# A graph network's two long scans: sums in single pieces around each lift, rows dealt by VectorE's load, squares and first casts on ScalarE

## The edit

It does four things in each of the two long stretches.

1. The sums are dealt in single pieces instead of units of five. A slot's pieces stand partly ahead of the lift (none where TensorE has a product of operands, up to 2 where it transposes operands, else up to 4) and the rest behind it. A slot with a product has 4 pieces in all, the others more.
2. The product of a block's operands moves from the end of TensorE's slot to before its pieces, the transposes from the end to before the lift, and the combination on VectorE from three slots after the front to four.
3. Every slot scans 2 rows between VectorE's top and low halves. The others are dealt behind the low half by a table of estimated costs, so that slots with splits, squares, fronts or combinations have fewer.
4. ScalarE makes the square, the first bf16 cast of the rows and the first bf16 cast of the squares, for all five groups ahead of its part of the stretch. VectorE keeps both subtractions and the second cast.

```diff
+for _s in range(PIECE0, PIECE_END):
+    _fronts = list(FRONT_SLOT.values())
+    _uses, _turns = _s - 2 in _fronts, _s - 1 in _fronts
+    _wide = PIECE_END - _s
+    _n = min(len(_left), 4 if _uses else -(-(len(_left) - 4 * _wide * NT // 80) * 80 // (_wide * (80 - NT))))
+    _n = len(_left) if _s == PIECE_END - 1 else max(_n, min(4, len(_left)))
+    _ahead = 0 if _uses else min(_n // 2, 2 if _turns else 4)
+    for _k in range(_n):
+        _b, _a = _left.pop(0)
+        (AHEAD if _k < _ahead else BEHIND)[_s].append((_b, _a))
...
-SCANNED = [range(s * REST // NSLOT, (s + 1) * REST // NSLOT) for s in range(NSLOT)]
...
+_cost = [1.2 * (_s in SPLIT_SLOT or _s in SQUARE_SLOT) * 3 + 0.8 * (_s in AT_FRONT) + 1.05 * (_s - BACK in AT_FRONT)
+         for _s in range(NSLOT)]
+ROWS_AHEAD = [2 if _s < ROWS_TO else 0 for _s in range(NSLOT)]
+ROWS_BEHIND = [0] * NSLOT
+while sum(ROWS_AHEAD) + sum(ROWS_BEHIND) < REST:
+    _s = min(range(ROWS_TO), key=lambda s: (_cost[s] + 0.52 * ROWS_BEHIND[s] - 0.3 * (s >= 78), s))
+    ROWS_BEHIND[_s] += 1
...
+            def cast_rows(l):
+                for g in range(NG):
+                    at = slice(g * GT, (g + 1) * GT)
+                    act.wait_ge(rows_ready, NG * l + g + 1)
+                    nc.scalar.copy(XS[0:NB, at, 0, 0:F], Y[0:NB, at])
+                    nc.scalar.activation(STD[:, at], Y[:, at], ACT.Square).then_inc(first_casts, 1)
+                    act.wait_ge(first_casts, 2 * (NG * l + g) + 1)
+                    nc.scalar.copy(XS[0:NB, at, 0, F:2 * F], STD[0:NB, at]).then_inc(first_casts, 1)
...
                 dense_pre(f"pre{l}")
+                cast_rows(l)
                 main_scan(l)
...
                     fold(s)
-                    for b, q in UNITS[s][:1]:
-                        unit(b, q)
-                    lift_absent(l, s)
-                    for b, q in UNITS[s][1:]:
-                        unit(b, q)
+                    if s - 2 in AT_FRONT:
+                        use_operands(main, l, AT_FRONT[s - 2])
+                    for b, a in AHEAD[s]:
+                        piece(b, a)
                     if s - 1 in AT_FRONT:
                         turn_operands(main, l, AT_FRONT[s - 1])
-                    if s - 2 in AT_FRONT:
-                        use_operands(main, l, AT_FRONT[s - 2])
-
+                    lift_absent(l, s)
+                    for b, a in BEHIND[s]:
+                        piece(b, a)
...
-                link(v.tensor_copy(p0, t))
+                if cast:
+                    link(v.tensor_copy(p0, t))
                 link(v.tensor_tensor(rest, t, p0, ALU.subtract))
                 link(v.tensor_copy(p1, rest))
                 link(v.tensor_tensor(p2, rest, p1, ALU.subtract))
...
-                t = tiles(Y[:], g)
-                link(v.tensor_tensor(tiles(STD, g), t, t, ALU.mult))
-                take_apart(tiles(STD, g), tiles(MEAN, g), g, F)
-
-            def split_rows(g):
-                take_apart(tiles(Y[:], g), tiles(MEAN, g), g, 0)
+                take_apart(tiles(STD, g), tiles(MEAN, g), g, F, cast=False)
+
+            def split_rows(l, g):
+                dve.wait_ge(first_casts, 2 * (NG * l + g + 1))
+                take_apart(tiles(Y[:], g), tiles(MEAN, g), g, 0, cast=False)
                 dve.sem_inc(y_parts, 1)
...
                     take_top(l, s)
-                    half = len(SCANNED[s]) // 2
+                    half = ROWS_AHEAD[s]
                     for i in SCANNED[s][:half]:
                         scan_row(l, i)
                     take_low(l, s)
-                    if s - 3 in AT_FRONT:
-                        back(main, l, AT_FRONT[s - 3])
+                    if s - BACK in AT_FRONT:
+                        back(main, l, AT_FRONT[s - BACK])
```

More of the change, by code:

```diff
@@ L3 @@
 from contextlib import ExitStack
+import itertools
 F32 = mybir.dt.float32
@@ L101 @@
 FOLD_SLOT = len(FOLDS) + 1
[L103 to L113, removed]
+PIECE0, PIECE_END, BACK = 6, NSLOT - 5, 4
+AHEAD = [[] for _ in range(NSLOT)]
+BEHIND = [[] for _ in range(NSLOT)]
+SUM_SLOT, FRONT_SLOT = {}, {}
+_left = [(_b, _a) for _b in range(NT) for _a in range(NT)]
+for _s in range(PIECE0, PIECE_END):
[8 more added lines that the diff above has]
+        (AHEAD if _k < _ahead else BEHIND)[_s].append((_b, _a))
+        if _a == NT - 1:
+            SUM_SLOT[_b] = _s
+            FRONT_SLOT[_b] = max(_s + 1, FRONT_SLOT.get(_b - 1, -3) + 3)
+assert not _left and FRONT_SLOT[NT - 1] + BACK < NSLOT and FRONT_SLOT[0] > FOLD_SLOT + 1
 AT_FRONT = {s: b for b, s in FRONT_SLOT.items()}
-SCANNED = [range(s * REST // NSLOT, (s + 1) * REST // NSLOT) for s in range(NSLOT)]
+SUMMED = {s: b for b, s in SUM_SLOT.items()}
+assert len(SUMMED) == NT
 SPLIT_SLOT = {1: 2, 3: 3, 5: 4}
@@ L122 @@
 for _s, _g in SQUARE_SLOT.items():
-    assert (0, _g) not in [u for _t in range(_s + 1) for u in UNITS[_t]]
+    assert (0, _g * GT) not in [u for _t in range(_s + 1) for u in AHEAD[_t] + BEHIND[_t]]
+ROWS_TO = NSLOT
+_cost = [1.2 * (_s in SPLIT_SLOT or _s in SQUARE_SLOT) * 3 + 0.8 * (_s in AT_FRONT) + 1.05 * (_s - BACK in AT_FRONT)
[5 more added lines that the diff above has]
+    ROWS_BEHIND[_s] += 1
+_at = [0] + list(itertools.accumulate(a + b for a, b in zip(ROWS_AHEAD, ROWS_BEHIND)))
+SCANNED = [range(_at[_s], _at[_s + 1]) for _s in range(NSLOT)]
 SUM, EXTREME = 0, 1
@@ L391, in gnn_kernel @@
         squares_ready = sem("squares_ready")
+        first_casts = sem("first_casts")
         summed = sem("summed")
@@ L858, in main_scan @@
                         turned_of(main, l, AT_FRONT[s - 1])
[L859 to L863, removed]
+                    if s in SUMMED:
+                        b = SUMMED[s]
+                        take_sums(k, b, b % 2, 2 * F)
+                        if b + 2 < NT:
+                            load_block(b + 2, b % 2)
                     if s + 1 in AT_FRONT:
@@ L1216, in main_scan, with piece @@
                 pe.wait_ge(fill_in, 48 * (l + 1))
[L1218 to L1221, removed]
+                def piece(b, a):
+                    if b == 0 and a % GT == 0:
+                        pe.wait_ge(squares_ready, NG * l + a // GT + 1)
+                    if a == 0:
                         pe.wait_ge(a_in[b % 2], 16 * (b // 2 + 1 + (k - 1) * ((NT + 1 - b % 2) // 2)))
-                    add_block(k, b, b % 2, b % 2, 2 * F, q * PART, (q + 1) * PART)
+                    add_block(k, b, b % 2, b % 2, 2 * F, a, a + 1)
                 def fold_blocks(i):
@@ L1711, in combine, with take_apart @@
                                             ALU.mult, ALU.add))
-            def take_apart(t, rest, g, at):
+            def take_apart(t, rest, g, at, cast=True):
                 t, rest = t[0:NB], rest[0:NB]
@@ L2122, in main_scan @@
                     if s in SPLIT_SLOT:
-                        split_rows(SPLIT_SLOT[s])
+                        split_rows(l, SPLIT_SLOT[s])
                     if s in SQUARE_SLOT:
@@ L2249, in _ @@
                 open_scan(main, looped=False)
-                split_rows(0)
-                split_rows(1)
+                split_rows(l, 0)
+                split_rows(l, 1)
                 main_scan(l)
```

## What the kernel has to compute

```python
def _pna_conv(x, src, dst, deg, avg_log, W_pre, b_pre, W_post, b_post, W_lin, b_lin):
    xi = x @ W_pre[:Fin]
    xj = x @ W_pre[Fin:]
    h = xi[dst] + xj[src] + b_pre
    degc = jnp.maximum(deg, 1.0)[:, None]
    mean = jax.ops.segment_sum(h, dst, N) / degc
    mean_sq = jax.ops.segment_sum(h * h, dst, N) / degc
    std = jnp.sqrt(jax.nn.relu(mean_sq - mean * mean) + EPS_VAR)
    mx = jax.ops.segment_max(h, dst, N)
    mn = jax.ops.segment_min(h, dst, N)
    ...
    agg = jnp.concatenate([mean, mx, mn, std], axis=-1)
    amp = jnp.log(degc + 1.0) / avg_log
    att = avg_log / jnp.log(degc + 1.0)
    out = jnp.concatenate([agg, agg * amp, agg * att], axis=-1)
    out = jnp.concatenate([x, out], axis=-1) @ W_post + b_post
    return out @ W_lin + b_lin
```

## The kernel as it stood

| | before |
|---|---|
| median of three runs | 2167.91 us |
| profiled execution, own time | 2159.61 us |
| its span | 2157.8 us |
| TensorE matmul busy | 1473.7 us (68%) |
| VectorE busy | 1528.7 us (71%) |
| ScalarE busy | 423.5 us (20%) |
| GpSimd busy | 840.3 us (39%) |
| 800 to 1000 us, TensorE, VectorE, ScalarE, GpSimd busy | 168.76, 149.81, 24.65, 121.30 us |
| granted TensorE clock, whole span and 800 to 1000 us | 0.865, 0.93 |

### One profiled run, no edit

The page is one execution under the profiler, slowest core; times in us unless marked ns, Lnnn a source line. Parts: engine busy times, 40 slices in busy tenths (PEclk is TensorE's granted clock), DMA queues, the critical chain, the costliest instruction groups (busy, mean ns, idle before and its releaser), DMA issues.

```text
span 2157.8 us, 31118 instructions
## 1 busy us (share of the span) xinstructions
PE 1473.7 (68%) x11444; PEld 1079.4 (50%) x11444; DVE 1528.7 (71%) x3672; ACT 423.5 (20%) x972; POOL 840.3 (39%) x843
## 2 busy tenths in 40 slices
PE   0267777667965688888788745645878877877354
PEld 0166767656863355555555523423555555555232
DVE  7889999783057967786777554778777767775557
ACT  3356666410010011111111100100111111111001
POOL 4400000024004555565556543055555655555430
PEclk9879898887987799999989867868999989998677
DMA  5223333323504456465646431144565555554420
GB/s 118 90 107 137 137 137 137 122 99 110 179 15 143 153 172 217 162 211 183 206 152 200 164 120 58 50 153 146 186 207 186 194 183 189 177 187 152 143 71 24
DMA packets 116258, 311.74 MB, mean 144 GB/s; under 512 B 20784, under 2 KB 72452, under 8 KB 115758
## 3 DMA queue, kind: packets, MB, share of 16 engines
q1 hardware_dynamic: 64848, 146.57, 20.0%
q10 hardware_dynamic: 23470, 105.20, 13.3%
q0 software_dynamic: 27824, 58.54, 9.1%
HBM read 167.97 MB, written 142.32 MB: 144 GB/s over the span
## 4 chain that ended last, share of the span: by engine, by line
PE 34%; DVE 33%; another core or an unknown queue 8%; issue 8%; DMA 7%; ACT 5%; POOL 2%; ACTq 1%; DVEq 0%; SPq 0%; POOLq 0%
PE ps L1074 17%; DVE accs L2059 6%; PE ps L1190 6%; DVE scanned L2094 5%; DVE accs L2041 4%; DMA counts<-A 3%; PE ps L1202 3%; DVE scanned L2090 3%; ACT A L726 3%; PE ps L1286 2%; DMA A<-counts 2%; PE ps L1099 2%; PE ps L1171 1%; PE ps L1325 1%
## 5 line engine op out<-in xcount | busy, mean ns | idle before, releaser
L1014 POOL DMA_INDIRECT scanned<-table,rest_idx x700 | 711.3, 1016 | 746.7 <-DVE scanned L2090 320.8
L1074 PE MATMUL ps<-big,A 125*128 125x128 bf16 (+1 forms) x7500 | 757.8, 260 | 60.1 <-issue 19.9
L1074 PEld LDWEIGHTS ps<-big,A 125*128 125x128 bf16 x7500 | 624.4, 104 | 191.1 <-issue 49.1
L1190 PE MATMUL ps<-S,big 126*128 126x500 bf16 (+1 forms) x1050 | 269.2, 399 | 218.2 <-DVE accs L2059 164.8
L2059 DVE TENSOR_TENSOR accs<-accs,ps 128x1000 f32<-128x1000 f32 (+1 forms) x154 | 166.7, 1082 | 261.7 <-remote 163.0
L1190 PEld LDWEIGHTS ps<-S,big 126*128 126x128 bf16 x1050 | 99.9, 106 | 338.3 <-DVE accs L2059 191.4
L2090 DVE SCALAR_TENSOR_TENSOR scanned<-scanned,rest_neg 128x128 f32<-128x128 f32 x700 | 241.2, 345 | 26.3 <-DMA scanned<-table,rest_idx 13.0
L2094 DVE SCALAR_TENSOR_TENSOR scanned<-scanned,rest_neg 128x128 f32<-128x128 f32 x700 | 240.9, 344 | 0.0
L1202 PE MATMUL ps<-S,lift 128*128 128x500 bf16 (+1 forms) x350 | 102.0, 371 | 96.5 <-DVE accs L2041 54.4
L2041 DVE TENSOR_TENSOR accs<-accs,ps 128x1000 f32<-128x1000 f32 (+1 forms) x154 | 165.6, 1076 | 0.1
L1099 PE MATMUL ps<-scanned 128*128 128x150 bf16 x1050 | 114.0, 251 | 66.8 <-DVE scanned L1607 58.9
(11 more groups left out here) (378 smaller groups left out, 1434.2 us busy)
## 6 DMA issues: line engine op xcount, KB each, us to landing
rest_history<-scanned SPq DMA_DIRECT2D x100, 896.0 KB
A<-counts ACTq DMA_DIRECT2D x75, 800.0 KB
S<-picks SPq DMA_DIRECT2D x60, 640.0 KB
picks<-S ACTq DMA_DIRECT2D x25, 800.0 KB
counts<-A ACTq DMA_DIRECT2D x25, 800.0 KB
scanned<-table,rest_idx POOLq DMA_INDIRECT x700
table<-Y SPq DMA_DIRECT2D x10, 320.0 KB, 2.5
S<-picks SPq DMA_DIRECT2D x10, 160.0 KB
```

The lines of the kernel that those rows point to most:

```text
L1014: nc.gpsimd.indirect_dma_start(out=rows[:, w, s, :], out_offset=None, in_=tables[1 + l], in_offset=bass.IndirectOffsetOnAxis(ap=rest_idx[: ...
L1074: m = nc.tensor.matmul(acc[:, bank, 0:width], A[0:NB, slot, a, :], XS[0:NB, a, c, 0:width], start=a == 0 and c == 0, stop=a == NT - 1 and ...
L1190: m = nc.tensor.matmul(ps[:, bank + h, 0:len(blocks) * NB], XS[0:NB + 1, a, c, 0:F], pick[0:NB + 1, part % RING, 0:len(blocks), a % PART, ...
```

## A guess before measuring

No engine was full in the long stretches; TensorE and VectorE were each late for the other. 2168 - 115 (shorter slots) - 20 (casts and squares moved to ScalarE) gives 2033 us, range 1985 to 2105.

## Timing with the edit

About level: a run takes 0.43% more time than it did.

The changed kernel takes 2178.9 us (median of 30 executions, 2169.8 to 2193.2). The kernel before, timed on the same chips, takes 2172.9 us (median of 30, 2158.8 to 2179.6). The ratio is 1.0043, with an interval of 1.0028 to 1.0057: the change costs about 9 us, where 135 were to be gained. The profiled execution of after (own time 2191.26 us) took longer than all but two of the 30, that of before (2159.61 us) was shorter than all but one, so the two profiles differ by 31.7 us where the medians differ by 6. What is read from these two profiles overstates the loss by about that much.

A forecast was written before the change was run, and what follows sets the result against it.

The forecast's parts named there:

- A slot falls from 6.67 to 5.95 us, 115 us in all: Long stretches: pieces around the lift and re-dealt rows save 0.7 us in some 80 slots of each layer.
- GpSimd needs 4.8 us a slot: Stretch from 830 to 1130 us: without the idles GpSimd needs 4.8 us a slot, TensorE 5.65, VectorE 5.1.
- where VectorE is light: Long stretches: rows put where VectorE has less other work help bring a slot to 5.95 us.
- Idle also costs clock: TensorE's selects: one after an idle of 4.29 us took 2.68 us, another 1.44.
- The head gains 20 us by ScalarE's casts and squares: First slots: square and two casts leave VectorE for five groups, 26 us, of which some 20 should stay.
- The way to a slower time: Long stretches: late gathers and ScalarE's operations keep slots at 6.67 us, head loses 10 us a layer: 2190 us; slower 0.05.

## Looking back

### Why the prediction was wrong

The prediction was 2033 us (1985 to 2105), with 90% for faster. The kernel takes 2178.9 us against 2172.9, a ratio of 1.0043 (1.0028 to 1.0057).

**The main cause.** The idle time of the steady slots (slots 8 to 85 of each long stretch) was taken for a fault of arrangement, and most of it comes with GpSimd's gathers: while they run, TensorE starts matmuls late, and many of its signals reach VectorE and ScalarE 3 to 7 us after the matmuls' recorded ends. I call these late signals; the profile names their releaser "remote". With 686 of the 700 gathers left out, the kernel before takes 1978.2 us and the changed one 1880.7. So the better arrangement is worth 97.5 us, but only without gathers; with them the changed kernel loses 298 us to them where the kernel before lost 195, and the difference, 103 us, takes back all that was gained. Without gathers VectorE's wait before the low half falls from 261.7 to 110.6 us in the kernel before and from 303.6 to 42.5 in the changed one. The time that VectorE waits for late signals in the two long stretches is 255 us after and 166 us before, and none in either kernel without gathers. That time is a sign of the effect and no measure of the loss: the changed kernel with 40 rows in its first eight slots has 207 us of it and is 1% faster than the kernel before. The second cause is in the change itself: its table of rows costs 1.5%, and turns the 1.1% that the rest gains into a loss.

**"A slot falls from 6.67 to 5.95 us, 115 us in all" failed.** It is the step where TensorE's 45.6 us and VectorE's 70.4 us of idle time in a stretch of 300 us were subtracted as if each engine could work through them. The steady slot went from 6.60 to 6.93 us in the two profiles, of which the after one was an execution 12 us longer than its median. Without gathers it goes from 5.54 to 5.07, 0.46 us less, which times 78 slots and two layers is 72 us: the sum's mechanism is right there and its size about two thirds of the predicted 0.7 us a slot. The profile of before could have warned. The prediction said that VectorE's 70.4 us were spent waiting for TensorE's lift; its own rows put 37.4 of them down to "remote" and 30.4 to the lift, and over the whole kernel it is 163.0 of 261.7 us. They are waits for the lift, but for a lift that the records show as finished, so the time can't be counted as given back when the lift is placed earlier.

**"GpSimd needs 4.8 us a slot" is right and beside the point.** GpSimd was weighed as a third engine with room to spare. It has that room, but its gathers cost others: on average each of the 686 is worth 0.43 us of the changed kernel's time (298 / 686), 0.28 us before. It isn't the bytes: with gathers of 16 instead of 128 numbers a row the changed kernel takes 2175.3 us, ratio 1.0029 (0.9989 to 1.0069). It isn't only how far GpSimd runs ahead: with 10 instead of 14 rows the late signals fell to 189 us, VectorE's waits for gathers to land rose from 16.0 to 65.3 us in the one line that starts a window of rows, and the time was 2171.5 us (1.0024, 0.9992 to 1.0057).

**Rows put "where VectorE is light" was the part that did the harm.** The table of costs takes rows out of the first eight slots of a layer (16 instead of 30), where splits and squares are, and puts them into the slots behind, each of which then needs more gathers. That the harm comes through the gathers is argued and not shown: no run has the table, or its undoing, without gathers. With the table undone the rest of the change gives 2143.8 us, ratio 0.9889 (0.9833 to 0.9945); the table alone in the kernel before gives 2221.2 us, ratio 1.0303 (1.0244 to 1.0362); and the changed kernel with 40 rows in those first slots gives 2131.5 us, ratio 0.9897 (0.9861 to 0.9932). Between this last and the changed kernel only 24 rows a layer differ in place. They cost the first eight slots 23 us and save the steady slots 76 by the profiles, so a row in the head costs 23 / 48 = 0.5 us and one in a steady slot up to 76 / 40 = 1.9. The changed kernel's profile was a long execution; with the 32 us by which the two ratios differ, the saving is about 55 us and the price 55 / 48 = 1.1 us a row, the last five slots included (an estimate from these figures). VectorE's own work on a row is 0.53 us, two instructions 0.26 us apart from start to start, and the table had counted 0.52. Nor is the price a constant: the table alone, in the kernel before, puts 14 rows a layer more into the steady slots, and there they cost 90 us, 3.2 each. The prediction saw that the head would scan fewer rows, and drew from it only that gathers might land too late; waits for gathers to land are small (16.0 us, 13.0 before). It did not ask what the slots that get the rows pay.

**"Idle also costs clock" holds, and went the other way.** In the kernel before, the select that took 2.68 us after an idle of 4.29 had a granted clock of 0.50 (903 to 906 us), and the one of 1.44 us had 1.00 (909 to 912). The granted clock from 800 to 1000 us fell from 0.93 to 0.91 with the change and is 1.00 and 0.99 in the changed kernel and the kernel before without gathers, where TensorE is busy for 197 and 178 of 200 us. TensorE's busy time rose by 41.6 us for the same matmuls, but the clock doesn't account for that: over the whole span it is 0.863 against 0.865, and the mean matmul of the sums takes 259 ns against 260. Matmuls that start one by one overlap less in the records.

**"The head gains 20 us by ScalarE's casts and squares" was right.** With these alone the kernel takes 2153.3 us, ratio 0.9921 (0.9879 to 0.9964), 17 us less. In the changed kernel VectorE does not wait for ScalarE's casts.

**TensorE's order alone** (single pieces of the sums on both sides of the lift) gives 2160.6 us, ratio 0.9975 (0.9945 to 1.0004): no change that can be told. Much of the 115 us was to come from this. VectorE waits 220 us for late signals in it, against 166 before. What this order would be worth without gathers was not run.

**The way to a slower time** that was named, gathers that land late, ends at 2190 us. That is near what was measured by luck, for it isn't what happened: VectorE waited 16.0 us for gathers to land against 13.0 before, and the first eight slots, which were to lose 10 us a layer by ScalarE's new work, got 15 and 19 us shorter.

**What stays open.** The runs show that GpSimd's gathers make TensorE late, and not how; nor do they tell whether it is the issuing on GpSimd or the fetching of 128 rows each time, since gathers of an eighth of the bytes fetch as many rows. A slot with gathers shows matmuls of the sums that start one by one some 0.7 us apart, but whether it is TensorE's instructions, its weight loads, or its signals that wait isn't to be read from the records. The Trainium skill, page "DMA: Bandwidth & Descriptors", section "SWDGE vs HWDGE vs iDMA", says that for DMAs issued from GpSimd software on that engine computes the descriptors, and for those of SyncE and ScalarE hardware does. It fits that the loads and stores of the latter two stay in the kernels without gathers, where no signal is late in the two long stretches, and that a gather of an eighth of the bytes costs as much; the page says nothing of TensorE, and no run here shows the mechanism. It also stays open why the row table alone costs 65 us in the kernel before while it costs 33 on top of the other parts; with units of 15 matmuls and uneven rows both engines wait more than in the kernel before (TensorE 283.9 us before its selects against 218.2), but no run varied one of the two.

### What to carry to other kernels

Before idle time between two engines is counted as a gain, look at what releases it: where the wait ends well after the recorded end of the instruction that it waits for ("remote" in a profile), don't count on reordering these two engines to give it back; leave the suspected third party out once and measure the ceiling first. Price a unit of work by what it costs in the place that it is moved to, measured by moving some (here 1.1 to 1.9 us against 0.5 for the same row), and not by its own busy time. A bundle of changes that measures as nothing can hide a gain and a loss of the same size: here the other parts together gave -1.1% and the table of rows +1.5%.

### What the hardware showed that was not expected

Gathers that GpSimd issues slow TensorE down although the two share no data in that stretch but through VectorE: the kernel before takes 2172.9 us with 700 of them and 1978.2 with 14, at the same length of VectorE's instructions. It seems not to be bound to the long stretches, though no run left out the gathers elsewhere. In the kernel before, at 500 us, TensorE runs blocks of 75 matmuls for sums. From 523 to 601 us, where nothing is gathered, their copies are 4.0 to 5.3 us apart; beside back-to-back gathers one took 7.1 us and the next 14.35 (the copies of their sums start at 497.08, 504.20 and 518.55 us):

```profile
504.20 0.37 ACT L713 ACTIVATE MS<-ps,small 128x128 f32 x1 [6.76 <-remote]
...
511.82 0.10 PEld L1074 LDWEIGHTS ps<-big,A 125*128 125x128 bf16 x1 [1.11 <-issue]
512.17 0.95 POOL L1047 DMA_INDIRECT Y<-rest_lists,slices  x1 [0.30 <-issue]
512.53 0.48 PE L1074 MATMUL ps<-big,A 125*128 125x128 bf16 x3 [1.55 <-issue]
512.54 0.20 PEld L1074 LDWEIGHTS ps<-big,A 125*128 125x128 bf16 x2 [0.62 <-issue]
513.25 0.10 PEld L1074 LDWEIGHTS ps<-big,A 125*128 125x128 bf16 x1 [0.50 <-issue]
513.95 0.26 PE L1074 MATMUL ps<-big,A 125*128 125x128 bf16 x1 [0.94 <-issue]
514.65 0.11 PEld L1074 LDWEIGHTS ps<-big,A 125*128 125x128 bf16 x1 [1.30 <-issue]
515.26 0.16 DVE L1919 TENSOR_TENSOR tiny<-tiny 128x1 f32<-128x1 f32 x1 [15.67 <-DMA Y<-rest_lists,slices]
515.35 7.29 PE L1074 MATMUL ps<-big,A 125*128 125x128 bf16 x102 [1.14 <-issue]
...
518.55 0.37 ACT L713 ACTIVATE MS<-ps,small 128x128 f32 x1 [13.98 <-PE ps L1074]
...
522.87 0.37 ACT L713 ACTIVATE MS<-ps,small 128x128 f32 x1 [3.95 <-PE ps L1074]
```

GpSimd's last gather starts at 512.17 and has landed by 515.26, when it releases VectorE; at 515.35 TensorE, which waits for nothing that the profile shows, goes back to a matmul every 0.07 us, after one to four of them every 0.7 us or more. The trace of the changed kernel has the same picture in this stage, with one block of 19.4 us.
